# Head attention: Q/K parts spilled in stack order with repeats, each stack filled by one 48-partition load on ScalarE's queue, preparation moved up a batch

### Which function is being tuned?

```python
q = split_heads(x @ Wq) + pos          # self; x is the layer norm of the residual
k = split_heads(x @ Wk) + pos
scores = einsum('bhqd,bhkd->bhqk', q, k) * DIM_K ** (-0.5)
attn = softmax(where(causal_mask, m_inf, scores))
out = einsum('bhqk,bhkd->bhqd', attn, v) @ Wo
...
scores = einsum('nqd,nkd->nqk', Qf, Kf) / sqrt(dk)    # cross; Kf, Vf from the context
scores = where(km == 0, -1e9, scores)
out = einsum('nqk,nkd->nqd', softmax(scores) * qm, Vf)
```

### Which lines change?

In the kernel before, each part is spilled once (3 parts each for Q and K), and the fill repeats Q's parts: six loads of 8 partitions (128 KB each) for Q, and loads of 24, 16 and 8 partitions for K, all on SP's queue, at the start of the group before the one that uses them. In the changed kernel the spill writes all six rows of the stack for Q and for K, repeats included (twice the bytes stored), and each stack is filled by a single load of 48 partitions (768 KB), issued on ScalarE's queue at the end of a group (batch r = 3, block j = 3). The preparation of a group (layer norm, projections, split into parts) starts up to one batch earlier, and the spills are issued in batches r = 2 and r = 3 instead of r = 3 and the next r = 0. ScalarE itself waits for the spills before it issues the fills.

```diff
-    Q_PARTS = [0, 0, 0, 1, 1, 2]
-    K_RUNS = [(0, 3), (3, 2), (5, 1)]
+    PLACES = [[(0, 0, 3), (1, 3, 5), (2, 5, 6)],
+              [(0, 0, 4, 3), (0, 5, 6), (1, 1, 5, 3), (2, 2, 3)]]
...
-        NSTACK = (len(Q_PARTS) + len(K_RUNS)) * 16
+        NSTACK = 2 * 16
+        HI = 16 * sum(p[0] == 0 for ps_ in PLACES for p in ps_)
+        LO = 16 * sum(p[0] > 0 for ps_ in PLACES for p in ps_)
...
+            def spill(n, gp, place, landed):
+                part, rows = place[0], slice(*place[1:])
+                count = len(range(*place[1:]))
+                sp.dma_start(io["spill"][gp, n, rows].rearrange("a p t -> p a t"),
+                             parts[n][:, part:part + 1, :].to_broadcast([128, count, GT])).then_inc(landed.sem, 16)
...
             def spill_hi(g, gp):
                 for n in range(2):
                     sp.wait_ge(hi_ready.sem, hi_ready.at(2 * g + n + 1))
-                    sp.dma_start(io["spill"][gp, n, 0], parts[n][:, 0, :]).then_inc(hi_spilled[gp].sem, 16)
+                    for place in PLACES[n]:
+                        if place[0] == 0:
+                            spill(n, gp, place, hi_spilled[gp])
...
-            def fill(gp, rows):
-                for row in rows:
-                    src = io["spill"][gp, 0, Q_PARTS[row]].rearrange("(d h) t -> d (h t)", h=H)
-                    sp.dma_start(Qs[DH * row:DH * row + DH, gp, :, :], src).then_inc(stacked[gp].sem, 16)
...
             def step(g, gp, r, left):
                 b = G * g + r
-                if r == 0 and left >= G:
-                    spill_rest(g + 1, 1 - gp)
-                    fill_high(g + 1, 1 - gp, pair(g, gp, 1))
-                    fill_rest(1 - gp, pair(g, gp, 1))
+                if r == 2 and left >= 2 * G - r:
+                    spill_hi(g + 2, gp)
+                if r == 3 and left >= 2 * G - r:
+                    spill_rest(g + 2, gp)
                 if left >= 2:
                     if r < 2:
                         place_row(b + 2, gp, r + 2)
                     else:
                         place_row(b + 2, 1 - gp, r - 2)
-                if r == 3 and left >= 2 * G - r:
-                    spill_hi(g + 2, gp)
...
# TensorE
+                    if r == 0 and j == 1 and left >= 2 * G:
+                        prep_transpose(g + 2)
                     if r == 0 and j == 3 and left >= 2 * G:
-                        prep_transpose(g + 2)
+                        prep_q(g + 2)
                     if r == 1 and j == 1 and left >= 2 * G - r:
-                        prep_q(g + 2)
-                    if r == 2 and j == 0 and left >= 2 * G - r:
                         prep_k(g + 2, gp, pair(g, gp, 2))
...
# ScalarE
+            def fill(g, gp, nth):
+                act.wait_ge(scored_t.sem, scored_t.at(NBLK * G * (g - 1)))
+                act.wait_ge(hi_spilled[gp].sem, hi_spilled[gp].at(HI * nth + HI))
+                act.wait_ge(lo_spilled[gp].sem, lo_spilled[gp].at(LO * nth + LO))
+                act.sem_inc(passed, 1)
+                for n in range(2):
+                    act.dma_start(stack[n][0:ROWS, gp, :, :],
+                                  io["spill"][gp, n].rearrange("a (d h) t -> (a d) h t", h=H)
+                                  ).then_inc(stacked[gp].sem, 16)
...
-                        if r == 1 and j == 0:
+                        if r == 0 and j == 2:
                             copy_hT(g + 2)
+                        if r == 1 and j == 1:
+                            high_qk(0, g + 2, gp, pair(g, gp, 1))
                         if r == 1 and j == 3:
-                            high_qk(0, g + 2, gp, pair(g, gp, 1))
+                            high_qk(1, g + 2, gp, pair(g, gp, 1))
+                        if r == 2 and j == 0:
+                            mid_qk(0, g + 2, gp, pair(g, gp, 1))
                         if r == 2 and j == 2:
-                            high_qk(1, g + 2, gp, pair(g, gp, 1))
-                        if r == 2 and j == 3:
-                            mid_qk(0, g + 2, gp, pair(g, gp, 1))
-                        if r == 3 and j == 1:
                             mid_qk(1, g + 2, gp, pair(g, gp, 1))
+                        if r == 3 and j == 3:
+                            fill(g + 2, gp, pair(g, gp, 2))
...
-    io["spill"] = nc.dram_tensor("spill_dram", [2, 2, 3, 128, GT], BF16, kind="Internal").ap()
+    io["spill"] = nc.dram_tensor("spill_dram", [2, 2, 6, 128, GT], BF16, kind="Internal").ap()
```

More of the change, by code:

```diff
@@ L326, in spill_rest @@
                     sp.sem_inc(passed, 1)
-                    sp.dma_start(io["spill"][gp, n, 1:3].rearrange("a p t -> p a t"),
-                                 parts[n][:, 1:3, :]).then_inc(lo_spilled[gp].sem, 16)
-            def fill(gp, rows):
-                for row in rows:
-                    src = io["spill"][gp, 0, Q_PARTS[row]].rearrange("(d h) t -> d (h t)", h=H)
-                    sp.dma_start(Qs[DH * row:DH * row + DH, gp, :, :], src).then_inc(stacked[gp].sem, 16)
[L336 to L353, removed]
+                    for place in PLACES[n]:
+                        if place[0] > 0:
+                            spill(n, gp, place, lo_spilled[gp])
             def place_row(b, gp, r):
@@ L383, in _ @@
             spill_hi(0, 0)
-            fill_high(0, 0, 0)
             spill_rest(0, 0)
-            fill_rest(0, 0)
             spill_hi(1, 1)
+            spill_rest(1, 1)
             place_row(0, 0, 0)
@@ L592, in high_qk @@
                 act.wait_ge(taken.sem, taken.at(2 * g + n + 1))
-                act.wait_ge(hi_spilled[1 - gp].sem, hi_spilled[1 - gp].at(32 * nth_before + 32))
+                act.wait_ge(hi_spilled[1 - gp].sem, hi_spilled[1 - gp].at(HI * nth_before + HI))
                 nc.scalar.activation(parts[n][:, 0, :], full[n][:, :], ACT.Copy).then_inc(hi_ready.sem, 1)
@@ L597, in mid_qk @@
                 act.wait_ge(rest_ready.sem, rest_ready.at(2 * g + n + 1))
-                act.wait_ge(lo_spilled[1 - gp].sem, lo_spilled[1 - gp].at(32 * nth_before + 32))
+                act.wait_ge(lo_spilled[1 - gp].sem, lo_spilled[1 - gp].at(LO * nth_before + LO))
                 nc.scalar.activation(parts[n][:, 1, :], full[n][:, :], ACT.Copy).then_inc(mid_ready.sem, 1)
+            def fill(g, gp, nth):
[7 more added lines that the diff above has]
+                                  ).then_inc(stacked[gp].sem, 16)
             act.wait_ge(s_ones, NONES)
@@ L609, in _ @@
                     copy_v(0, 0)
+                fill(g, g, 0)
             def exponentials(n, half_, j):
@@ L721, in step @@
                         select(NBLK * b + j + 3, r % 2 if j < 1 else (r + 1) % 2, (j + 3) % NBLK)
-                    if r == 0 and j == 1 and left >= 2 * G:
+                    if r == 0 and j == 0 and left >= 2 * G:
                         root(g + 2)
                     if left >= 2 * G - r:
+                        if r == 1 and j == 1:
+                            rest(0, g + 2)
                         if r == 1 and j == 3:
-                            rest(0, g + 2)
-                        if r == 2 and j == 2:
                             rest(1, g + 2)
-                        if r == 3 and j == 0:
+                        if r == 2 and j == 1:
                             low(0, g + 2)
-                        if r == 3 and j == 2:
+                        if r == 2 and j == 3:
                             low(1, g + 2)
@@ L889, in step @@
                             row_stats(g + 2)
-                        if r == 0 and j == 2:
+                        if r == 0 and j == 1:
                             apply_norm(g + 2)
+                        if r == 1 and j == 0:
+                            take(0, g + 2)
                         if r == 1 and j == 2:
-                            take(0, g + 2)
-                        if r == 2 and j == 1:
                             take(1, g + 2)
```

### What did one profiled run look like?

How to read it: one execution, slowest core, us unless ns; L and a number is a source line. 1 busy time by engine, 2 the same in 40 slices (tenths; PEclk the granted TensorE clock), 3 DMA queues, 4 the chain that set the end, 5 groups by cost and what they waited for, 6 DMA issues and landing times. The chain is left out here.

```text
span 1377.9 us, 22331 instructions
## 1 busy us (share of the span) xinstructions
PE 1000.9 (73%) x6990; PEld 629.4 (46%) x7031; DVE 546.4 (40%) x1635; ACT 366.3 (27%) x749; POOL 304.3 (22%) x408
## 2 busy tenths in 40 slices
PE   3485979789597934678679669684869977674796
PEld 1243444344253412344345345343757656453695
DVE  3234333334233233343244244226931154565674
ACT  1123223223132311133223123231124425232111
POOL 2123313233131221122122022011100133211552
PEclk9998555557655555555555555555579989797898
DMA  4424043141330014441341342200122210103112
GB/s 116 65 40 70 10 61 50 20 69 31 39 57 14 2 49 76 54 69 41 46 73 38 43 76 45 28 4 11 39 60 61 59 52 2 30 30 101 32 46 77
DMA packets 47424, 64.94 MB, mean 47 GB/s; under 512 B 11048, under 2 KB 39112, under 8 KB 45704
## 3 DMA queue, kind: packets, MB, share of 16 engines
q1 hardware_dynamic: 47368, 64.24, 24.7%
HBM read 46.19 MB, written 17.30 MB: 46 GB/s over the span
## 5 line engine op out<-in xcount | busy, mean ns | idle before, releaser
L615 ACT ACTIVATE a_PT<-a_psT 128x512 f32<-128x512 f32 x128 | 76.4, 597 | 325.7 <-PE a_psT L435 325.7
L688 POOL TENSOR_SCALAR_AFFINE_SELECT a_PT<-a_PT 128x512 f32<-128x512 f32 x128 | 81.2, 635 | 323.4 <-ACT a_PT L615 323.3
L615 ACT ACTIVATE c_PT<-c_psT 128x512 f32<-128x512 f32 x128 | 76.3, 597 | 285.9 <-PE c_psT L435 285.5
L435 PE MATMUL c_psT<-c_qs,c_ks 51*128 51x128 bf16 x512 | 77.1, 304 | 91.0 <-DMA c_qs<-c_negm 90.7
L791 DVE TENSOR_REDUCE a_mx<-a_psS 128x4 f32<-128x512 f32 x128 | 87.8, 686 | 139.3 <-PE a_psS L428 139.1
L791 DVE TENSOR_REDUCE c_mx<-c_psS 128x4 f32<-128x512 f32 x128 | 87.0, 683 | 80.8 <-PE c_psS L428 80.5
L435 PE MATMUL a_psT<-a_qs,a_ks 50*128 50x128 bf16 x512 | 72.6, 290 | 59.8 <-DMA a_qs<-a_negm 59.1
L435 PEld LDWEIGHTS c_psT<-c_qs,c_ks 51*128 51x128 bf16 x512 | 43.8, 127 | 151.4 <-issue 76.8
L428 PE MATMUL c_psS<-c_ks,c_qs 49*128 49x128 bf16 x512 | 79.2, 309 | 19.1 <-DMA c_ks<-spill_dram 18.0
L435 PEld LDWEIGHTS a_psT<-a_qs,a_ks 50*128 50x128 bf16 x512 | 41.2, 122 | 111.6 <-issue 65.4
L428 PE MATMUL a_psS<-a_ks,a_qs 48*128 48x128 bf16 x512 | 72.4, 288 | 15.4 <-issue 14.3
(11 more groups left out here) (252 smaller groups left out, 1770.9 us busy)
## 6 DMA issues: line engine op xcount, KB each, us to landing
a_qs<-spill_dram SPq DMA_DIRECT2D x48, 128.0 KB
c_qs<-spill_dram SPq DMA_DIRECT2D x48, 128.0 KB
rb_w<-w_dram SPq DMA_DIRECT2D x16, 256.0 KB, 3.0
e_w<-ew_dram SPq DMA_DIRECT2D x16, 256.0 KB, 3.0
a_ks<-spill_dram SPq DMA_DIRECT2D x8, 384.0 KB
c_ks<-spill_dram SPq DMA_DIRECT2D x8, 384.0 KB
dwt_dram<-ra_dwt SPq DMA_DIRECT2D x8, 320.0 KB, 2.7
rc_dwt<-dwt_dram SPq DMA_DIRECT2D x8, 320.0 KB, 3.1
```

Of the source, the lines that this page charges most:

```text
L435: return nc.tensor.matmul(psT[j % 2][:, k, :], Ks[0:KT, gp, h, r * T:(r + 1) * T], Qs[0:KT, gp, h, r * T:(r + 1) * T], start=True, stop=Tr ...
L615: nc.scalar.activation(PT[:, half_, j, :, :], psT[j % 2][:, :, :], ACT.Exp, scale=SCALE).then_inc(exp_done.sem, 1)
L688: nc.gpsimd.affine_select(out=PT[:, half_, j, :, :], in_=PT[:, half_, j, :, :], compare_op=ALU.is_ge, fill=0.0, base=0, pattern=[[0, HB], ...
```

### What were the times without the change?

| | before |
|---|---|
| time, median of 3 | 1373.84 us (1370.53 to 1380.74) |
| the profiled execution: its time, its span | 1379.61 us, 1377.9 us |
| TensorE busy | 1000.9 us (73%) |
| VectorE, ScalarE, GpSimd busy | 546.4, 366.3, 304.3 us |
| mean granted TensorE clock | 0.659 of full speed |
| TensorE's one wait for the first stack, self and cross | 18.4 us, 18.0 us |
| one spill store of 256 KB, from issue to landing, median | 2.2 us (Q), 2.4 to 2.5 us (K) |
| granted clock, 0 to 100, 100 to 150, 150 to 300 us | 1.00, 0.77, 0.50 |
| granted clock in each 50 us from 550 to 800 us (cross) | 0.50 |

### What was expected?

The prediction took TensorE to set the time, standing still once a group for the row maxima. Row waits of 150 us, less 28 for stacks, less 12 for transposes, gave 110 us saved: 1264 us, range 1228 to 1325 us.

### What happened to the run time?

Run time went down by 10.9%.

| | before | changed |
|---|---|---|
| time, median of all executions | 1372.18 us (4; 1363.28 to 1380.74) | 1247.92 us (4; 1219.34 to 1284.09) |
| ratio | 1 | 0.8915, 95% interval 0.8805 to 0.9024 |
| profiled execution: time, span | 1379.61, 1377.9 us | 1219.34, 1217.6 us |
| a second measurement, made later: median | 1377.21 us (13) | 1270.34 us (4; 1267.27 to 1281.88) |
| its ratio | 1 | 0.9266, interval 0.9193 to 0.9339 |

The account below looks back on a forecast made before the run.

Parts of the forecast that it names:

- behind them in the queue: At group boundaries, the two small row DMAs are late because they are issued right behind nine fill loads on the same queue.
- what would vanish, 150 us: Transposed scores' waits for row maxima, 59.1 us in self and 90.7 us in cross attention, should nearly vanish.
- Stacks: 28 us expected: Waiting for fills before a new group's first scores: about 2 us at each of 14 boundaries, 28 us lost.
- The length of the fill: Both 48-partition loads at a group's end were estimated at 13 to 16 us, against some 23 us for the old fills.
- its slack: From the fill's issue to the next group's first scores: about one and a half batches, about 14 us.
- Transposes: 12 us expected: Transposes asked for half a batch earlier may cost TensorE about 1 us in each of 12 groups, 12 us.
- The clock: A smaller risk: self attention has the full clock only until about 130 us, and denser work could lose it sooner.

### Why was the prediction right in its direction and wrong in its cause and size?

**The main cause.** Forecast were 1264 us (1228 to 1325) from 1374; measured were a ratio of 0.8915 (1223 us) and later, for the same kernel, 0.9266 (1270 us). The gain comes from the fill of the stacks: as one 48-partition load a stack it takes 13.2 us in place of some 23, and it is issued early enough to be over before TensorE wants either the new stack or the late rows. The proof is that with the same repeats, queue and times but six 8-partition loads for each large one the fill took 26 us and the kernel 1387.9 us, ratio 1.0085: in the whole the gain was gone. (Of the 74.1 us won in the steady part of cross attention 24.3 were left, and the beginnings of the two attentions were 31.6 us longer than before.) The waits that went are those for the row maxima, 59.1 us in self and 90.7 us in cross attention before, 2.5 us at the boundaries after.

**The step that failed: "behind them in the queue".** The prediction took the rows to be late because SyncE issues them behind nine fills on one queue, and so expected any other queue to free them. With the rows alone moved to ScalarE's queue the kernel took 1365.1 us in the median (1335.7 to 1377.2; ratio 0.9751) and in the profiled execution still waited 130.5 us for them: a row issued at 622.1 on an empty queue landed at 637.7, at the fill's end. With the fills put back on SyncE's queue, the queue of the rows, the changed kernel took 1251.6 us (0.9099) and kept its 40.1 us a group in cross attention. The queue was not what cost; the DMA engines behind both queues were. What the prediction had right is the size of what would vanish, 150 us, for the reason that the fill became short and early.

**Early and short add up, but for the beginnings.** With the new loads at the old times the kernel took 1291.3 us (0.9299); with the old loads at the new times and on the new queue 1373.1 us (0.9988). In cross attention, at half clock, a group took 51.1 us before, 44.3 with the short loads alone, 46.6 with the early start alone, 40.1 with both: 6.8, 4.5 and 11.0 us less. That the early start alone was worth nothing in the whole comes from the beginnings, 30.3 us longer: the second group's fill then held back the very first rows, so that the first transposed scores began at 76.9 us in place of 63.6.

**Stacks: 28 us expected, none measured.** The length of the fill was forecast well (13 to 16 us, measured 13.2), its slack was not: 14 us expected, but in cross attention the fill is issued at 545.7 and the first score of the new group comes at 564.8, 19 us. The forecast divided four batches evenly, and they are not even: the batch with the transposes and projections takes 15.1 of the 40.1 us, and it lies in this stretch.

**Transposes: 12 us expected, 27.1 us measured.** Moved from block 3 to block 1, they wait 2.0 us in self for the layer norm and 2.5 us in cross attention, where VectorE takes V between, in each of six groups. With the transposes one block later the kernel took 1214.8 us beside 1270.3 us; of the 55 us 9.3 came in cross attention, where these waits shrank from 15.0 to 7.3 us, and 45.1 in self attention, where TensorE waited as long as before but ran more of the time at the full clock.

**The clock: nothing in the sum, and named as a risk on the wrong side.** The first profiled execution was 160.3 us shorter in span than the one before: 83.8 in self attention, 74.1 in cross, 2.4 elsewhere. In cross attention the waits account for it: 90.7 gone, 15.0 and 2.5 come, 73.2. In self attention they give 59.1 less 12.1, 47.0; the other 36.8 us are TensorE's pace. In a second execution of the same kernel, with the same waits, self attention took 377.9 in place of 333.3 us, which is only 39.2 us less than before. So between the two lie 44.6 us that are not the change's, the range of 97 us held one measurement and missed the other by 5 us, and without any gain of clock the change is worth about 47 and 74 us, 121 us, less what the clock takes or gives. The second execution was 110.1 us shorter in span than the kernel before, just the 110 us of the forecast, but by luck: 28 us for stacks that cost nothing stand against 15 us too little for the transposes, 8 us that the clock took in self attention, and some 5 us of small items. Why the clock stayed at full speed for longer in one execution than in the other stays open, and with it why the kernel with later transposes had the longer full-speed stretches in its profile and short times in all four executions.

### What carries over to other kernels?

Here a pair of small DMAs on the critical path was complete only at the end of the large fill beside it, whichever queue issued it (15.6 us after the issue on a queue of its own, 18.6 us on the fill's); so look at the moments in which the large transfer runs, and at its DMA share, before giving the small one a queue of its own. A share that stays near one half during a load is a sign that its shape uses half of the engines: here 8 partitions against 48 made 26 us of 13, and storing twice the bytes, which no wait of TensorE in the steady groups points to, was a cheap price for the shape. An earlier transfer can also come too early: look at what it holds back at the beginning. And where TensorE runs at either clock by turns, compare a stage at one clock throughout (here cross attention, equal to 0.2 us between executions), or the clock passes for the change.

### What did the runs show of the hardware that was not expected?

A 4 KB DMA of 16 short pieces, 1.7 us alone, took 15.6 us when another queue's 8-partition fill was under way. Beside the 48-partition fill it took 5.4 to 6.4 us at the boundaries of cross attention, issued 7 to 8 us behind the fill, and up to 12.2 us at its beginning; being on the other queue gave it no way past.

In the self attention of two traces of the changed kernel and of the one with later transposes, every fall of TensorE from the full clock came behind a pause, some of them of only 2.0 to 2.1 us. That the pause makes the fall is not shown: in the kernel with only the rows moved to ScalarE's queue the clock also fell at 87.3 and at 295.6 us, with no pause over 0.6 us in the eight microseconds before. These windows of the first trace of the changed kernel show a pause with nothing done for two microseconds:

```profile
108.00:109.00 1.00, 0.00 (x1) 0.00 (x0) 0.96 (x4) 0.00 (x0) 0.83 (x2) 1.00 0.76 98
109.00:110.00 1.00, 0.00 (x0) 0.00 (x0) 0.99 (x4) 0.00 (x0) 0.00 (x0) 1.00 1.14 147
110.00:111.00 1.00, 0.95 (x7) 0.63 (x8) 0.00 (x0) 0.00 (x0) 0.00 (x0) 0.70 0.82 115
111.00:112.00 1.00, 1.00 (x6) 0.35 (x4) 0.00 (x0) 0.56 (x2) 0.00 (x0) 0.50 1.27 180
```

The column of the granted clock is not the pace early in a program. It reads 1.00 from the start in both kernels, but in the kernel before four transposed scores took 0.60 us at 94.9 us, as they do at 0.50, and 0.39 us only later. The windows of the same stretch, first of the kernel before and then of the changed one, show 40 and 72 matmuls at the same reading:

```profile
92.00:98.00 6.00, 5.53 (x40) 2.71 (x39) 2.27 (x4) 2.14 (x5) 2.33 (x3) 1.00 0.01 1
```

```profile
92.00:98.00 6.00, 5.91 (x72) 3.15 (x70) 3.45 (x9) 3.22 (x8) 3.99 (x6) 1.00 0.24 78
```
